# Last layer of a graph network on one core: rows kept feature-major from the gather to the last sums

## The diff under test

In `first_sums` VectorE only fills; TensorE multiplies the gathered and the filled rows by the identity into one PSUM tile, which adds them and turns them so that features lie on partitions. ScalarE copies the tile out and squares it, and both instructions accumulate the norm sums. Of the four stages of a chunk one is copied to a tile that stays in SBUF through the layer, the other three go to HBM. Both norms now use one function on sums that lie on partitions. `second_product` loads three quarters, applies relu in place, multiplies without transposing, writes the result with bias over its input, and stores three quarters; squares are shared between ScalarE and VectorE, and the sum comes from the sums of the relus by one more product. `last_sums` reads three quarters; ScalarE takes three of the four copies out of PSUM where it took two, and makes one widened copy of the flags per piece instead of two. Loops of the last two phases are written out.

```diff
--- before.py
+++ after.py
@@ -1814,19 +1814,20 @@
 CB = 112
 
 
-def first_sums(nc, K, O, table, fill, init, out, stats):
-
-
-    HW = SG * D // 2
+def first_sums(nc, K, O, table, fill, init, out, res, stats):
+
+
+    W, GB, NCH = SG * D, SG // 4, EC // CB
+    halves = ((0, 512), (512, W))
     with phase(nc, "z") as ph:
         G = Gather(nc, K, ph, table, D, K.dst_s)
         a = [ph.sb(f"a{k}", [P, SG, D]) for k in range(2)]
-        sq = ph.sb("sq", [P, SG, D])
-        one = ph.sb("one", [P, 1])
-        zz = ph.sb("zz", [P, HW])
-        p1, p2 = ph.ps("p1", [1, HW]), ph.ps("p2", [1, HW])
-        s_in, s_z, s_out = ([ph.sem(f"{x}{k}") for k in range(2)] for x in ("in", "z", "out"))
-        s_own, s_scan, s_sq, s_pe, s_one, s_fin = (ph.sem(x) for x in ("own", "scan", "sq", "pe", "one", "fin"))
+        zs = [ph.sb(f"zs{m}", [P, W]) for m in range(3)]
+        junk = [ph.sb(f"junk{k}", [P, W]) for k in range(2)]
+        pz = [ph.ps(f"pz{k}", [P, 1024]) for k in range(2)]
+        s_in = [ph.sem(f"in{k}") for k in range(2)]
+        s_out = [ph.sem(f"out{m}") for m in range(3)]
+        s_own, s_scan, s_pe, s_ev = (ph.sem(x) for x in ("own", "scan", "pe", "ev"))
         pairs = STAGES // 2
         with nc.Block() as block:
 
...
-
-                def turn(i, k, more):
-
-                    t = i * 2 + k
-                    sp.wait_ge(s_z[k], i + 1)
-                    sp.dma_start(out.rearrange("(p c) w -> p (c w)", p=P)[:, bass.ds(t * (SG * D), SG * D)],
-                                 G.st[k][:].rearrange("p c w -> p (c w)")).then_inc(s_out[k], 16)
+                                 fill[0:EP, :].rearrange("(p c) w -> p (c w)", p=P)[:, bass.ds(t * W, W)]).then_inc(s_in[k], 16)
+
+                def turn(i, m, more):
+
+                    k, t = m % 2, i * 4 + m
+                    sp.wait_ge(s_pe, t + 1)
+                    sp.nop(nofuse=True)
                     if more:
-                        load(i + 1, k)
-                    sp.wait_ge(s_out[k], 16 * i + 16)
-                    sp.nop(nofuse=True)
-                    sp.wait_ge(s_pe, t + 2)
+                        G.load_index(sp, k, t + 2)
+                        sp.wait_ge(s_scan, t + 2)
+                        sp.nop(nofuse=True)
+                        load_rows(k, t + 2)
+                    if m:
+                        sp.wait_ge(s_ev, t + 3)
+                        sp.nop(nofuse=True)
+                        sp.dma_start(out[bass.ds(i * P, P), (m - 1) * W:m * W], zs[m - 1][:]).then_inc(s_out[m - 1], 16)
+
+                for m in range(3):
+                    sp.sem_inc(s_out[m], 16)
+                for k in range(2):
...
             @block.vector
             def _(v):
                 st = Steps(v, s_own)
-                st.did(v.memset(one[:], 1.0))
-                st.did(v.memset(zz[:], 0.0))
-                st.settle()
-                v.sem_inc(s_one, 1)
 
                 def turn(i, k, first):
 
@@ -1884,49 +1883,47 @@
                                                     init[:, c:c + 1] if first else a[1 - k][:, SG - 1, c:c + 1], ALU.mult, ALU.add))
                     st.settle()
                     v.sem_inc(s_scan, 1)
-                    v.wait_ge(G.s_rows[k], (16 * SG) * i + 16 * SG)
-                    st.step(v.tensor_tensor(G.st[k][:], a[k][:], G.st[k][:], ALU.add))
-                    v.sem_inc(s_z[k], 1)
 
                 turn(0, 0, True)
                 turn(0, 1, False)
                 with v.Fori(0, pairs - 1) as i:
-                    st.loop(i, 2 * (D + 1))
+                    st.loop(i, 2 * D)
                     turn(i + 1, 0, False)
                     turn(i + 1, 1, False)
                 st.end_loop(pairs - 1)
-                v.wait_ge(s_fin, 1)
-                st.did(v.tensor_copy(stats[:, 0, :], p1[:]))
-                st.did(v.tensor_copy(stats[:, 1, :], p2[:]))
-                st.settle()
-
-            @block.scalar
-            def _(act):
-                act.sem_inc(s_pe, 1)
-                with act.Fori(0, pairs) as i:
-                    for k in range(2):
-                        act.wait_ge(s_z[k], i + 1)
-                        act.wait_ge(s_pe, i * 2 + k + 1)
-                        act.activation(sq[:], G.st[k][:], ACT.Square).then_inc(s_sq, 1)
 
             @block.tensor
             def _(pe):
-                pe.wait_ge(s_one, 1)
-                pe.matmul(p1[:], one[:], zz[:], start=True, stop=False, skip_group_check=True)
-                pe.matmul(p2[:], one[:], zz[:], start=True, stop=False, skip_group_check=True)
                 with pe.Fori(0, pairs) as i:
                     for k in range(2):
                         t = i * 2 + k
-                        pe.wait_ge(s_z[k], i + 1)
-                        zf, sf = G.st[k][:].rearrange("p c w -> p (c w)"), sq[:].rearrange("p c w -> p (c w)")
-                        for m in range(2):
-                            pe.matmul(p1[:], one[:], zf[:, HW * m:HW * m + HW], start=False, stop=False, skip_group_check=True)
-                        pe.wait_ge(s_sq, t + 1)
-                        for m in range(2):
-                            mm = pe.matmul(p2[:], one[:], sf[:, HW * m:HW * m + HW], start=False, stop=False, skip_group_check=True)
+                        pe.wait_ge(s_scan, t + 1)
+                        pe.wait_ge(s_ev, t + 1)
+                        pe.wait_ge(G.s_rows[k], (16 * SG) * i + 16 * SG)
+                        for g in range(GB):
+                            to = pz[k][:, g * P:(g + 1) * P]
+                            for n, x in enumerate((G.st[k], a[k])):
+                                mm = pe.matmul(to, x[:, 4 * g:4 * g + 4, :].rearrange("p c w -> p (c w)"), K.ident[:], start=n == 0, stop=n == 1)
                         mm.then_inc(s_pe, 1)
-                pe.matmul(p1[:], one[:], zz[:], start=False, stop=True, skip_group_check=True)
-                pe.matmul(p2[:], one[:], zz[:], start=False, stop=True, skip_group_check=True).then_inc(s_fin, 1)
+
+            @block.scalar
+            def _(act):
+                act.sem_inc(s_ev, 2)
+                with act.Fori(0, NCH) as i:
+                    for m in range(4):
+                        k = m % 2
+                        act.wait_ge(s_pe, i * 4 + m + 1)
+                        act.nop(nofuse=True)
+                        act.sem_inc(G.s_free[k], 1)
+                        if m:
+                            act.wait_ge(s_out[m - 1], 16 * i + 16)
+                            act.nop(nofuse=True)
+                        for n, (c0, c1) in enumerate(halves):
+                            to = zs[m - 1][:, c0:c1] if m else res[:, bass.ds(i * W + c0, c1 - c0)]
+                            at = bass.ds(i * 8 + 2 * m + n, 1)
+                            act.activation(to, pz[k][:, c0:c1], ACT.Identity, accum_out=stats[:, 0, at])
+                            ins = act.activation(junk[k][:, c0:c1], pz[k][:, c0:c1], ACT.Square, accum_out=stats[:, 1, at])
+                        ins.then_inc(s_ev, 1)
 
 
 def bn_coefficients(v, st, s_a, s_b, total, total_sq, pad, gamma, beta, scale, shift, t, eps):
@@ -1948,191 +1945,10 @@
     st.step(v.tensor_tensor(shift, beta, t, ALU.subtract))
 
 
-def norm1(nc, K, stats, z, coef):
-
-    with phase(nc, "bn1") as ph:
...
-def second_product(nc, K, z, coef, out, sums):
-
-
...
-                    k, g = n // G7, n % G7
-                    zf = zi[k][:].rearrange("p c w -> p (c w)")
-                    if g == 0:
-                        pe.wait_ge(s_in[k], 16 * i + 16)
-                    pe.wait_ge(s_r, i * G14 + n + 1)
-                    for m in range(4):
-                        mm = pe.transpose(pt[n % G7 % 4][:, m * P:(m + 1) * P], zf[:, (4 * g + m) * P:(4 * g + m + 1) * P], K.ident[:])
-                    mm.then_inc(s_t, 1)
...
-                    pe.wait_ge(s_r, i * G14 + n + 4)
-                    pe.wait_ge(s_e, i * G14 + n + 1)
-                    pe.matmul(py[n % G7 % 4][:], m2[:], rT[n % G7 % 4][:], start=True, stop=True).then_inc(s_p, 1)
-
-                transposes(0, 0)
...
-                            n = k * G7 + g
-                            v.wait_ge(s_p, i * G14 + n + 4)
-                            v.tensor_scalar(yT[k][:, g * 512:(g + 1) * 512], py[n % G7 % 4][:], b2[:, 0:1], None, ALU.add).then_inc(s_e, 1)
-                        v.wait_ge(s_e, i * G14 + (k + 1) * G7 + 3)
-                        v.sem_inc(s_y[k], 1)
-                        st.step(v.tensor_reduce(sums[:, 0, bass.ds((i * 2 + k) * G7, 1)], yT[k][:], AX.X, ALU.add))
-                        v.sem_inc(s_y[k], 1)
...
-def norm2(nc, K, sums, yT, coef):
-
-    NCH, G7 = EC // CB, CB // 16
-    with phase(nc, "bn2") as ph:
+def norm(nc, K, name, sums, squares, rows, gamma, beta, coef):
+
+    NCH, W = EC // CB, SG * D
+    with phase(nc, name) as ph:
         c = ph.sb("c", [P, 10])
         eps = ph.sb("eps", [P, 1])
         gath = ph.sb("gath", [P, P])
...
```

(352 more changed lines are left out.)

171 lines of the change are left out of this document (7 added, 164 removed).

## The program it belongs to

```python
row, col = (edge_index[0], edge_index[1])
ef = jnp.concatenate([x[row], x[col]], axis=-1)
h = jax.nn.relu(batch_norm(ef @ W1 + b1, gamma1, beta1))
h = jax.nn.relu(batch_norm(h @ W2 + b2, gamma2, beta2))
out = jax.ops.segment_sum(h, row, num_segments=x.shape[0])
```

## The kernel as it stood

| | |
|---|---|
| time, median of 3 (range) | 11047.85 us (11040.89 to 11049.11) |
| time of the profiled execution | 11074.53 us |
| its span | 11072.6 us |
| `first_sums`: first gather starts, last gather starts | 8515.7, 10530.3 us |
| `first_sums` of the last stage: add starts, last copy of the norm sums starts | 10532.71, 10541.38 us |
| first norm: first and last operation start | 10543.01, 10549.69 us |
| `second_product`: first operation, last store issued | 10550.86, 10730.93 us |
| second norm: first and last operation start | 10739.15, 10748.22 us |
| `last_sums`: first load issued, last copy of rows starts | 10749.41, 10924.59 us |
| `finish`: first operation starts | 10932.53 us |
| granted TensorE clock, 8560 to 10440 us / 10600 to 10720 us / 10800 to 10920 us | 0.56 / 0.96 / 0.58 to 0.59 |
| busy in 10640 to 10680 us (40 us) | PE 33.09, DVE 30.17, ACT 30.46 us; DMA share 0.77 |
| busy in 10840 to 10880 us (40 us) | PE 21.22, DVE 37.35, ACT 29.48 us; DMA share 0.83 |

### Profiler output for the unedited kernel

One profiled execution on the slowest core, in us unless ns is written; L12 is line 12 of the kernel. 1 busy time (PEld: TensorE's weight loads), 2 busy tenths in 40 slices (PEclk: granted clock), 3 DMA queues, 4 the chain that ended last, 5 costly groups with the idle time before them and its releaser, 6 DMA issues. The chain is left out here.

```text
span 11072.6 us, 100386 instructions
## 1 busy us (share of the span) xinstructions
PE 4389.2 (40%) x23132; PEld 2373.7 (21%) x23132; DVE 6424.5 (58%) x15258; ACT 2789.2 (25%) x5562; POOL 7904.7 (71%) x7620
## 2 busy tenths in 40 slices
PE   2556772000233333310011999999971111111162
PEld 2445552000222222200011333333320000000031
DVE  7998883063555555528963999999971111111164
ACT  0001220041011111003741666666640000000053
POOL 3777777767677777775977777777757777777716
PEclk9999999999999999999999999999985555555585
DMA  6524443151222222233651222222211111111164
GB/s 246 188 28 92 110 109 55 21 163 50 70 65 63 67 65 63 67 131 125 238 173 30 38 40 39 39 39 41 41 26 31 40 38 38 40 38 38 38 233 153
DMA packets 799429, 887.88 MB, mean 80 GB/s; under 512 B 569978, under 2 KB 682371, under 8 KB 782497
## 3 DMA queue, kind: packets, MB, share of 16 engines
q1 hardware_dynamic: 533552, 500.93, 15.3%
q0 software_dynamic: 231360, 151.58, 7.7%
q10 hardware_dynamic: 34320, 233.60, 5.7%
HBM read 485.01 MB, written 412.47 MB: 81 GB/s over the span
## 5 line engine op out<-in xcount | busy, mean ns | idle before, releaser
L505 POOL DMA_INDIRECT net_g_st<-tab,net_g_ix x1568 | 1661.3, 1059 | 521.7 <-issue 498.3
L505 POOL DMA_INDIRECT sort_g_st<-table_rows,sort_g_ix x1568 | 1482.7, 946 | 635.9 <-issue 509.6
L1245 POOL DMA_INDIRECT perm<-pm_buf,pm_ix x1568 | 1523.8, 972 | 527.0 <-issue 496.8
L505 POOL DMA_INDIRECT z_g_st<-tabB,z_g_ix x1568 | 1516.7, 967 | 512.7 <-issue 498.9
L1485 DVE TENSOR_TENSOR net_pr<-net_pp,net_hk 128x1024 f32<-128x1024 f32 x1176 | 1411.9, 1213 | 193.9 <-PE net_pp L1591 125.4
L452 PE MATMUL pm_rk_look<-pm_rk_run_sb,pm_rk_oh_hi_t 98*128 98x128 f32 x1568 | 571.3, 488 | 1174.0 <-DVE pm_rk_before L409 1158.8
L1888 DVE TENSOR_TENSOR z_g_st<-z_a,z_g_st 128x896 f32<-128x896 f32 x56 | 61.5, 1098 | 1604.2 <-DMA z_g_st<-tabB,z_g_ix 1604.2
L1591 PE MATMUL net_pp<-net_fT,wall 32*128 32x512 f32 x4704 | 898.4, 644 | 32.0 <-DVE net_pr L1485 30.0
L1923 PE MATMUL z_p<-z_g_st,z_one 128*1 128x448 f32 x224 | 175.4, 937 | 1726.2 <-DVEq L1889 1726.2
L1600 PE MATMUL net_py<-net_pr,sel 128*32 128x512 f32 x4704 | 768.3, 614 | 0.7 <-ACT net_o L1741 0.7
L472 ACT COPY pm_rk_run_sb<-run 98x128 f32<-98x128 f32 x784 | 208.7, 266 | 1880.7 <-PE run L449 1546.9
(11 more groups left out here) (462 smaller groups left out, 12072.5 us busy)
## 6 DMA issues: line engine op xcount, KB each, us to landing
rowsS<-ws_row SPq DMA_DIRECT2D x56, 1848.0 KB
fill_d<-sort_zero ACTq DMA_DIRECT2D x17, 3136.0 KB
sort_rk_krow<-key_rows ACTq DMA_DIRECT2D x56, 896.0 KB
pm_rk_krow<-key_rows ACTq DMA_DIRECT2D x56, 896.0 KB
unpack_in<-perm SPq DMA_DIRECT2D x8, 3724.0 KB
ws_in<-perm SPq DMA_DIRECT2D x56, 532.0 KB
fill_s<-sort_zero ACTq DMA_DIRECT2D x9, 3136.0 KB
pm_in<-fill_d SPq DMA_DIRECT2D x56, 504.0 KB
```

The lines of the kernel that those rows point to most:

```text
L505: g.indirect_dma_start(S.st[k][:, j, :], None, S.table, bass.IndirectOffsetOnAxis(ap=S.ix[k][:, j:j + 1], axis=0)).then_inc(S.s_rows[k], 16)
L1245: g.indirect_dma_start(out, bass.IndirectOffsetOnAxis(ap=ix[k][:, j:j + 1], axis=0), buf[k][:, j, :], None).then_inc(s_put[k], 16)
```

## Measured

Faster: a run takes 0.76% less time than it did.

The changed kernel takes 10965.34 us (median of 4, 10956.76 to 10968.25) where the kernel before takes 11048.48 us (median of 4). The ratio is 0.9924, with a 95% interval of 0.9912 to 0.9936: 83 us faster.

The account below looks back on a forecast made before the run. Each phase has its own limit: GpSimd's gathers, then TensorE in the second product, then VectorE in the last sums. The terms -28 + 15 - 47 - 26 = -86 gave 10962 us, range 10910 to 11010.

Parts of the forecast that it names:

- The gathers, forecast -28 us: Gather phase of `first_sums`: without VectorE's add, 28 of about 32 us of excess gather time come back.
- The end of the gather phase, forecast +12 us: After the last gather: fourteen pairs of products, two ScalarE passes and the store make the new way 12 us longer.
- the 3 forecast: First norm: taking the second norm's form adds 3 us.
- The second product, forecast -47 us: `second_product`: 61.8 us of transposes go, products keep 108 us; three nearly equal engines, about 140 us, minus 47.
- The last sums, forecast -26 us: `last_sums`, bound by VectorE: one shorter copy replaces two, 6.0 to 5.0 us a piece, minus 26 us.
- The adverse case: Gather phase: TensorE's added work at low clock frees buffers some 4 us late in 56 stages, plus 224, 11180 us; slower 0.04.

## Review

### Why the total came out as predicted although one step failed

The change made the kernel 83 us faster, 10965 against 11048 us, and 10962 us had been predicted. The total is right by luck: one step failed by 25 us, and three others, mis-sized by 29 us together on the other side, filled the gap.

**Main cause.** By the two traces, read phase by phase, the gain comes from two places. The gather phase is 34.8 us shorter, because GpSimd's gathers no longer meet VectorE's add of rows in SBUF: with such an add put back, 31.0 us came back. The second product is 58.1 us shorter, because TensorE's transposes and a quarter of the loads and stores are gone: with TensorE's time put back 36.6 us came back, with the traffic put back 29.4. Two other places add 3.0 us, and the last sums give almost nothing.

**The gathers, forecast -28 us, measured -34.8: the mechanism was right.** GpSimd's 1568 gathers set the length of that phase, and VectorE's add of gathered and filled rows, once per stage, made a gather that met it last up to 1.86 us instead of 0.94. With an add of that size put back on scratch data in the changed kernel the phase grew by 31.0 us, from 1979.8 to 2010.8, and the longest gather from 1.04 to 1.86 us. With the same add reading one operand from PSUM the phase stayed at 1980.5 us. So the gain is the absence of a VectorE add that reads two SBUF operands; that TensorE does the adding matters only because it does not have this effect. VectorE's 32 scans of a stage stay in the changed kernel; by its code they read two SBUF operands too, 256 ns each, and no gather there is longer than 1.04 us. Whether the length or the kind of the instruction makes the difference, no run here shows. The Trainium skill, page "SBUF — State Buffer", section "SBUF: two separate sides", calls the port pair that VectorE and GpSimd share "an **exclusive lock**, not a bandwidth split", taken by a VectorE operation with two SBUF inputs only against a GpSimd operation that reads SBUF. For the add the runs agree: 1.86 us at most with two SBUF inputs, 1.06 us with one of them in PSUM; which access of the gather waits, no run here shows. The prediction took the measured excess of the gathers' busy time over their median, 32 us, and cut it to 28; the whole of it came. Some 4 us of the 34.8 did not come back with the add and stay open.

**The end of the gather phase, forecast +12 us, measured +0.5: mis-sized.** The last stage's 28 matmul instructions take about 5 us and ScalarE's four passes 2.3 us; the add, the two sets of norm products and the copies of before took 9.3 us, so the new way is no longer than the old. The first norm grew by 2.5 us, as the 3 forecast.

**The second product, forecast -47 us, measured -58.1: right in kind, but the limit was misread.** The prediction took TensorE to be busy for 170 of the 188 us before, by adding up two groups of matmuls that overlap. Counted once, TensorE was busy for 141.0 us, and 33 to 34 of 40 us in the middle, so it was not the limit all the time. For 26.4 us it waited for VectorE, which stood in sums of 3.89 us over whole chunks between its bias adds, each of 13 waits behind one of them; the change takes these sums out, and the prediction did not count the wait. TensorE's time does matter: with five of the eight products of each chunk issued twice in the changed kernel, TensorE is busy for 140.3 us again, 40.00 of 40 us in the middle, and the phase rose from 130.2 to 166.8 us. That is still 21.5 us short of the 188.3 before. The waits for the sums are of that size, but no run puts the sums or the loops of before back, so this part is read from the trace and not shown. The prediction also gave the loaded and stored bytes no part. With the quarter of the rows loaded and stored again the phase took 159.6 us, 29.4 more, with the DMA engines busy all the time in its middle, at 412 GB/s. So with either of the two undone the phase takes about 160 to 167 us, and it takes both to come to 130. The term was too small because the products were put at 108 us and the three engines were thought to overlap badly: the products take 91.9 us counted once, and VectorE in fact works 39.35 of 40 us in the middle. Part of the gain was given back at the start, where the first relu waits 18.65 us for a small load of the bias, issued after four big ones; the first matmul comes 7.5 us later in the phase than before. No run puts that order back.

**The last sums, forecast -26 us, measured -1.2: this step failed.** The prediction added up VectorE's instructions, found about 1 us less for each of 28 pieces, and took the phase to be as short as their sum. The instructions did shrink, by 24.2 us (160.7 to 136.5 us busy in scans, small adds and copies), but VectorE's idle time ahead of its PSUM copies grew by 23.1 us, from 16.6 to 39.7. The change hands ScalarE three of the four PSUM banks, and ScalarE reaches their copies only after widening the flags and after its relus. TensorE's transposes of the next piece follow those copies, and VectorE, in program order, copies the fourth bank of the next piece before it runs the scans of the present one. Moving that one copy behind the scans, with all work the same, cut the phase from 181.9 to 157.4 us and the whole kernel to 10943.02 us, a ratio to the kernel before of 0.9903 (0.9887 to 0.9920). That is the 26 us forecast, nearly all of it; the size was right and the order of the instructions was left out. The traffic was not the limit: the same bytes flow at 323 GB/s in the swapped order.

**The adverse case** named was a gather buffer freed 4 us late in each stage, 11180 us in all. It did not occur: in the last stage the products end some 7 us after the last gather started, and by the code the buffer is not needed until the next stage's gathers are through, 35 us later. GpSimd's idle time ahead of the gathers of the whole phase is 513.1 us, where it was 512.7.

Some 9 us between the sum of the phases (-91.8) and the difference of the medians (-83.1) are not explained; the stretch ahead of the change, from the start to the first gather, took between 8489.9 and 8515.7 us in the profiled executions.

### What to carry to other kernels

Shorter instructions on the bounding engine bring time only where the next one is ready: before adding up an engine's busy time, follow one period through the engines in program order and see which copy stands ahead of the long work without being needed for it. Where GpSimd's gathers set the pace, look for long VectorE instructions with two SBUF operands that meet them (here an add of 1.09 us), and compare the maximum of the gathers' durations with their median. Do not add up the busy times of groups of matmuls to find TensorE's share of a stage; they can overlap, so take its busy time in one window, and look at what it waits for. Where a stage has two limits close together, undo each half of a change by itself; the gain belongs to neither alone.

### What was not expected of the hardware

The changed kernel with the second product's old traffic put back moved 412 GB/s there with a DMA share of 1.01, loads and stores together, where the kernel before moved 306 GB/s at 0.77 in a window of the same phase. The changed kernel shows a share of 1.00 already at 375 GB/s, so a full share did not yet mean the highest rate. A 128x896 float add takes 1.09 us with both operands in SBUF and as long with one in PSUM, but only the first costs GpSimd up to 0.9 us a time. In the last sums of the changed kernel the 14 transposes of one piece, from 10707.65 us on, took 3.2 us at a granted clock of 0.53 of full speed, close to the lower of its two levels (1.2 GHz), and such transposes were on the path only because of the order of one copy.
